# One core, four graph and expert layers: four clears, a dropped store, a dispatch in 16 bits, later bias loads

**Trace summary.** One profiled execution on the slowest core, in us unless ns is written; L12 is line 12 of the kernel. 1 busy time (PEld: TensorE's weight loads), 2 busy tenths in 40 slices (PEclk: granted clock), 3 DMA queues, 4 the chain that ended last, 5 costly groups with the idle time before them and its releaser, 6 DMA issues. The chain is left out here.

```text
span 2778.1 us, 49420 instructions
## 1 busy us (share of the span) xinstructions
PE 2120.4 (76%) x10310; PEld 1620.8 (58%) x10311; DVE 1889.0 (68%) x5294; ACT 939.2 (34%) x2244; POOL 1481.3 (53%) x1278
## 2 busy tenths in 40 slices
PE   4487887787786178999997777888778885679990
PEld 2465655665564156777775345555555554479990
DVE  5587888888888453333543947888988887654446
ACT  0022222222221042222233216777777771113232
POOL 0288888888887301777630017777777760025540
PEclk8587888888887586999998788999999998679995
DMA  7567777777777621223123547777777773532225
GB/s 253 128 90 103 121 109 111 108 116 114 108 120 98 136 94 51 41 70 72 37 87 105 180 144 219 209 206 214 214 205 213 220 197 110 185 114 70 70 66 190
DMA packets 257866, 368.03 MB, mean 132 GB/s; under 512 B 36662, under 2 KB 199493, under 8 KB 257477
## 3 DMA queue, kind: packets, MB, share of 16 engines
q0 software_dynamic: 109808, 194.70, 35.1%
q1 hardware_dynamic: 128021, 141.48, 16.7%
q10 hardware_dynamic: 19904, 30.41, 3.1%
HBM read 250.65 MB, written 115.83 MB: 132 GB/s over the span
## 5 line engine op out<-in xcount | busy, mean ns | idle before, releaser
L991 POOL DMA_INDIRECT sum_tab<-Vs,spot x416 | 662.8, 1593 | 175.2 <-issue 103.7
L2412 POOL DMA_INDIRECT KV<-kv_tab,iS x448 | 446.8, 997 | 157.3 <-issue 129.9
L897 PE MATMUL psV<-XN,Bs 128*128 x832 | 301.6, 466 | 98.6 <-issue 92.3
L2613 PE MATMUL psO<-msg,hot 128*128 128x264 f32 x896 | 238.8, 412 | 91.5 <-DVE agg L2527 68.7
L897 PEld LDWEIGHTS psV<-XN,Bs 128*128 128x128 f32 x832 | 149.1, 216 | 224.7 <-issue 217.0
L2600 PE MATMUL psQ<-Qs,hotT 128*128 x904 | 235.1, 400 | 47.5 <-issue 28.4
L2613 PEld LDWEIGHTS psO<-msg,hot 128*128 128x128 f32 x896 | 169.8, 199 | 143.3 <-issue 117.8
L966 ACT COPY Vs<-psV 128x512 f32<-128x512 f32 x208 | 121.7, 585 | 317.2 <-PE psV L897 169.7
L2600 PEld LDWEIGHTS psQ<-Qs,hotT 128*128 128x128 f32 x904 | 164.5, 197 | 105.6 <-issue 83.2
L1378 POOL DMA_INDIRECT ST<-h_tab,src x192 | 182.9, 953 | 58.5 <-issue 58.5
L907 PE MATMUL psR<-fall,same 128*128 128x1 f32 x832 | 144.3, 308 | 67.0 <-DVE same L751 67.0
(11 more groups left out here) (593 smaller groups left out, 4322.5 us busy)
## 6 DMA issues: line engine op xcount, KB each, us to landing
lowB<-low_tab SPq DMA_DIRECT2D x30, 512.0 KB
sum_tab<-zeros ACTq DMA_DIRECT2D x52, 256.0 KB, 3.0
kb_room<-key_rows SPq DMA_DIRECT2D x104, 128.0 KB, 3.6
parts<-sum_tab SPq DMA_DIRECT2D x20, 640.0 KB
ye_tab<-Ye SPq DMA_DIRECT2D x20, 640.0 KB, 3.5
Y<-ye_tab SPq DMA_DIRECT2D x20, 640.0 KB
lowB<-sort_tab SPq DMA_DIRECT2D x23, 384.0 KB, 6.3
keyB<-sort_tab SPq DMA_DIRECT2D x22, 384.0 KB
```

Source lines behind the costliest of these rows:

```text
L897: ins = nc.tensor.matmul(psV[:, r % 2, x, :], Bs[:, q % 2, 2 * h + x, :], XN[:, bass.ds(t, 1), :].rearrange("p a d -> p (a d)"), start=Tru ...
L991: pool.indirect_dma_start(out=sum_tabs[k], out_offset=bass.IndirectOffsetOnAxis(ap=spot[:, s, u:u + 1], axis=0), in_=Vs[:, j % VR, :], in_ ...
L2412: pool.indirect_dma_start(out=KV[:, s, u, :], out_offset=None, in_=kv_tab, in_offset=bass.IndirectOffsetOnAxis(ap=iS[:, s, u:u + 1], axis= ...
L2613: ins = nc.tensor.matmul(psO[:, x // 2, 0:AW], hot[:, QU * slot + x, :], msg[:, (k - 1) % 2, x, :, :].rearrange("p h c -> p (h c)"), start ...
```

**Old kernel.**

| | us |
|---|---|
| median of 3 runs | 2781.28 |
| lowest, highest | 2776.77, 2782.31 |
| the profiled execution | 2779.93 |
| its span, first to last instruction | 2778.1 |

**Reference program.**

```python
x = x + gnn0(layernorm(x), src, dst, edge_weight, ...)   # 50000 weighted edges, segment sum
x = x + ffn0(layernorm(x)[None], ...)[0]                  # gates by graph attention, 4 experts
x = x + gnn1(layernorm(x), src, dst, ...)                 # attention over the same edges
x = x + ffn1(layernorm(x)[None], ...)[0]                  # 16 experts, two for each row

def ffn1(x, gate_w, gate_b, w1, b1, w2, b2, gamma, beta):
    topk_vals, topk_idx = top_k(x @ gate_w + gate_b, 2)
    topk_w = softmax(topk_vals)
    h = relu(einsum('bsh,ehf->bsef', x, w1) + b1)
    expert_out = einsum('bsef,efh->bseh', h, w2) + b2
    y = x + sum(topk_w * expert_out[topk_idx])
    return (y - mean(y)) / sqrt(var(y) + eps) * gamma + beta
```

**Patch.** Four edits. The 52 clears become four, one for each table; the source is `zeros`, broadcast 13 times. The store of `XN` is dropped, and its semaphore. In the dispatch the one-hots are held in 16 bits; the name of a row becomes two numbers that 16 bits hold exactly, the tile's number (up to 49) and the row in it plus 1 (up to 128), side by side in one product of 128 columns; afterwards they are put together. In the sparse experts SP waits for the first four gathers before it loads beta and b2.

```diff
@@ items_phase, ACT
                         for k in range(NTAB):
-                            for z in range(ZP):
-                                act.dma_start(sum_tabs[k].rearrange("(p z j) f -> p z (j f)", p=P, z=ZP)[:, z, :], zeros[:, :]).then_inc(blank, 16)
+                            act.dma_start(sum_tabs[k].rearrange("(p z j) f -> p z (j f)", p=P, z=ZP),
+                                          zeros[:, :].unsqueeze(1).broadcast_to([P, ZP, SUM_ROWS // P // ZP * D])).then_inc(blank, 16)
@@ items_phase, SP
-                        for g in range(NG):
-                            sp.wait_ge(normed, (g + 1) * GT)
-                            sp.dma_start(table_rows(xn_table)[:, group(g), :], XN[:, group(g), :]).then_inc(stored, 16)
-                        sp.wait_ge(stored, 16 * NG)
                         sp.wait_ge(k_out, 64)
@@ gnn0_phase, POOL
-                        pool.wait_ge(blank, 16 * NTAB * ZP)
+                        pool.wait_ge(blank, 16 * NTAB)
@@ dispatch_phase
-                name = sb("name", [P, 2, NT])
+                tile_n, row1 = sb("tile_n", [P, 2, NT]), sb("row1", [P, 1])
-                hot_row = within(2 * HB * P).rearrange("p (s u e) -> p s u e", s=2, e=P)
-                hot_col = within(2 * HB * KB).rearrange("p (s u k) -> p s u k", s=2, k=KB)
+                hot_row = within(HB * P).bitcast(BF16).rearrange("p (s u e) -> p s u e", s=2, e=P)
+                hot_col = within(2 * HB * KB).bitcast(BF16).rearrange("p (s u n k) -> p s u n k", s=2, n=2, k=KB)
@@ dispatch_phase, PE
-                                ins = nc.tensor.matmul(psV[:, 0:KB], hot_row[:, g % 2, u, :], hot_col[:, g % 2, u, :],
+                                ins = nc.tensor.matmul(psV[:, 0:2 * KB], hot_row[:, g % 2, u, :], hot_col[:, g % 2, u, :, :].rearrange("p n k -> p (n k)"),
@@ dispatch_phase, DVE
-                            c.inc(v.tensor_scalar(name[:, n, :], k128[:, :], iota_part[:, 0:1], float(n * NP + 1), ALU.add, ALU.add))
+                            c.inc(v.tensor_scalar(tile_n[:, n, :], iota_free[:, 0:NT], float(n * NT), None, ALU.add))
+                        c.inc(v.tensor_scalar(row1[:, :], iota_part[:, :], 1.0, None, ALU.add))
...
-                            c.seq(v.tensor_tensor(hot_col[:, g % 2, :, :], iota_free[:, 0:KB].unsqueeze(1).broadcast_to([P, HB, KB]), wide(side(1), KB), ALU.is_equal))
-                            c.seq(v.tensor_tensor(hot_col[:, g % 2, :, :], hot_col[:, g % 2, :, :], wide(names, KB), ALU.mult))
+                            c.seq(v.tensor_tensor(hot_col[:, g % 2, :, 1, :], iota_free[:, 0:KB].unsqueeze(1).broadcast_to([P, HB, KB]), wide(side(1), KB), ALU.is_equal))
+                            c.seq(v.tensor_tensor(hot_col[:, g % 2, :, 0, :], hot_col[:, g % 2, :, 1, :], wide(numbers, KB), ALU.mult))
+                            c.seq(v.tensor_scalar(hot_col[:, g % 2, :, 1, :], hot_col[:, g % 2, :, 1, :], row1[:, 0:1], None, ALU.mult))
...
-                        c.seq(v.tensor_copy(named[:, :], psV[:, 0:KB]))
+                        c.seq(v.tensor_copy(named[:, :], psV[:, KB:2 * KB]))
+                        c.seq(v.scalar_tensor_tensor(named[:, :], psV[:, 0:KB], float(P), named[:, :], ALU.mult, ALU.add))
@@ sparse_experts_phase, SP
+                        for s in range(S):
+                            sp.wait_ge(x_in[s], 16)
                         sp.dma_start(bet[:, :], f1_beta.partition_broadcast(P)).then_inc(beta_in, 16)
```

More of the change, by code:

```diff
@@ L223, in _, with items_phase @@
                             c.seq(v.tensor_scalar(tile[:, :], iota_free[:, :], iota_part[:, :], None, op))
-        def items_phase(srcI, dlI, wI, tile_row, key_rows, nbrU, dlN, tile_u, goal_rows, zeros, XN, xn_table):
+        def items_phase(srcI, dlI, wI, tile_row, key_rows, nbrU, dlN, tile_u, goal_rows, zeros, XN):
             ctx, sb, ps, sem = phase()
@@ L257, in items_phase @@
                 x_in = [sem(f"x_in{g}") for g in range(NG)]
-                row_st, stats, rooted, inverse, normed, stored = (sem(n) for n in ("row_st", "stats", "rooted", "inverse", "normed", "stored"))
+                row_st, stats, rooted, inverse, normed = (sem(n) for n in ("row_st", "stats", "rooted", "inverse", "normed"))
                 group = lambda g: slice(g * GT, (g + 1) * GT)
@@ L2086, in _ @@
                         side = lambda x: part[:, x, :, :].rearrange("p n t -> p (n t)")
-                        names = name[:, :, :].rearrange("p n t -> p (n t)")
+                        numbers = tile_n[:, :, :].rearrange("p n t -> p (n t)")
                         for g in range(NG):
@@ L2969, in bass_gnn_moe_kernel @@
                         XN = keep_sb(g_ctx, "XN0", [P, NT, D])
-                        items_phase(srcI, dlI, wI, tile_row, key_rows, nbrU, dlN, tile_u, goal_rows, zeros, XN, xn_tab)
+                        items_phase(srcI, dlI, wI, tile_row, key_rows, nbrU, dlN, tile_u, goal_rows, zeros, XN)
                         sort_start_phase(f0_edges[1, :], f0_edges[0, :], keyC, loC, hiC, carriedC)
```

**Outcome.** The kernel now needs 0.64% less time.

| | us | runs |
|---|---|---|
| before, median | 2781.66 (2775.27 to 2782.31) | 6 |
| after, median | 2759.09 (2756.83 to 2770.65) | 6 |
| after / before | 0.9936, interval 0.9917 to 0.9956 | |
| profiled run before | 2779.93, span 2778.1 | 1 |
| profiled run after | 2758.53, span 2756.5 | 1 |

What follows compares the result with a forecast made beforehand. No engine bounds it throughout: barrier-separated phases, with waits in the opening, dispatch and sparse experts' head. 23.5 + 3.7 - 0.5 = 26.7 us off 2779.93 leaves 2753.2; the before median lies 1.35 higher, so 2754.5 us, range 2746.5 to 2769.5.

Steps and rivals of the forecast that it cites:

- Part 1: Opening: four clears instead of 52 free ACT at 45.1 us, so DVE resumes at 45.6 instead of 61.36, 15.8 us earlier.
- The W2r rows: Four large DMAs on ACT's queue: the fourth issue ended at 2429.7, when the second transfer had landed; basis for ACT's release.
- second rival: Opening: each large clear holds ACT until its own end, so the release doesn't come; 12.7 us gained, 2768.6 us; chance 0.13.
- first rival: Opening: broadcast clears run on fewer DMA engines, landing near 635 us; kernel slower, some 3300 us; chance 0.03.
- Part 2: Opening: without the rows' store, the goals' store lands in 4 us, next phase at 60.3; with Part 1 23.5 us.
- The 0.8 us for the next phase's loads: Next phase's first loads share DMA engines with the clears' last 2.7 us: 0.8 us back (0 to 2).
- Part 3: Dispatch in 16 bits: 6.0 us of DVE waits for PE go, 2.05 and 0.25 are added: 3.7 us gained (-0.25 to 4.65).
- third rival: Dispatch: the mixed multiplication is slow and DVE's extra work eats the wait; 2758.5 us; chance 0.07.
- Part 4: Sparse experts' head, biases behind the first gathers: 0.5 us lost, ends -2.3 and +2.1.
- The clock I named: Sparse experts: PE idles until the additions end; if its clock falls back, next blocks run at 1.2 GHz: 0 to 2 us.
- A third size: Sparse experts: the 2048 KB of b2 need some 7.2 us to land, by 2473, before the additions end at 2475.7.
- The 3 us that the forecast named for an untouched phase: Phases in between: one longer or shorter by more than 3 us would make the sum wrong without any step being so.

Runs made afterwards that it cites:

- store dropped alone: The kernel before with only the first store of the normed rows dropped, clears, dispatch and biases unchanged: 0.9969 of before (0.9953 to 0.9984).
- two clears later: The changed kernel with two of the four clears issued by ACT in the next phase, behind its first loads: 0.9947 of before (0.9929 to 0.9965).
- the clears earlier: The changed kernel with two clears issued once x has landed, biases at once, beta's additions between the blocks: 0.9914 of before, median 2753.49 us.
- the run with this part alone: The kernel before with only the dispatch in 16 bits: 0.9996 of before (0.9985 to 1.0007).
- the run repeated: The changed kernel once more with no edit: 0.9941 of before (0.9920 to 0.9963).
- the thirty products: The changed kernel plus 30 unread 128 x 128 matrix products where TensorE idles during beta's additions: 0.9924 of before (0.9905 to 0.9942).
- beta first: The changed kernel with beta's load issued at once and only b2 behind the gathers: 0.9941 of before (0.9922 to 0.9959).

**Why the prediction held, and where its sum was off.**

**Part 1, the release: right, 1.3 us off.** The W2r rows said that the fourth issue returns when the second transfer has landed; forecast 45.1, measured 46.4, with the second clear's landing at 44.9. DVE resumed 14.6 us earlier, not 15.8. The second rival (each issue held until its own end) fell with that. ACT's issuing fell from 35.84 to 21.64 us for the same bytes, and the engine's next work came that much earlier. The Trainium skill calls the time saved on the issuing engine usually small beside the DMA ("DMA: Bandwidth & Descriptors", "Issuing engines are not separate DMA queues"); here it was 14.2 us beside the transfer's 39, and two square roots stood behind the issues. The first rival fell too: the broadcast clears moved 375 to 383 GB/s, so the new dimension of 13 confined nothing.

**Part 2, the landing of the goals' store: the step that failed.** I took 4 us, with 5 as the upper end "if its small packets wait for the clears". It took 7.5 us, as long as the clears took; alone it takes 2.9 (store dropped alone, two clears later). The 3.0 us that I leaned on are the landing of small clears, issued one every 0.69 us, so that some four were under way; when the goals' store was issued at 56.32, the last large clear still had 7.4 us to go. The sum had the number for it: the last clear was put at 63.0, and beside clears the goals' store landed with the last of them (63.8 and 63.7; with the clears earlier 60.6 and 59.9). With 1.1 us of barrier behind 63.0 that is 64.1; 64.86 was measured. The 0.8 us for the next phase's loads, on the other hand, didn't come: by 64.86 nothing was left under way, and DVE waits 3.1 us for the loads as before. Parts 1 and 2 gave 19.7 us instead of 23.5. Part 2 alone gave 10.1 for a forecast of 9.5.

**Part 3: right.** 3.6 us against 3.7, and 3.65 in the run with this part alone. The new tensor_scalar took 0.386 us against 0.38 from its two neighbours, the multiplication stayed at 0.825, DVE's waits for TensorE went, and the third rival with them.

**Part 4: mis-sized.** 0.5 us lost was the forecast, 2.7 the measurement in the profiled run, 1.65 in the run repeated. Two terms. Beta's addition began 8.2 us after the fourth gather's issue instead of 6.9; over the runs with both biases behind all four gathers it was 6.0 to 8.2, so 6.9 was a fair middle and this run at its end. What varied was beta's landing: 5.3 us behind its issue in the profiled run, 3.1 in the run repeated, for 3.6 in the sum; why was not followed. The clock I named, with 0 to 2 us, and then took almost nothing; the pair that differs by the thirty products alone puts it at 1.5 us. And the profiled run of before was one of those that kept it. A third size cost nothing in the changed kernel and held DVE for 3.4 us in the run with beta first: b2 was to land 7.2 us after its issue and took 8 to 10.

**The sum.** 26.7 was forecast; 4 us fewer in the opening, 2 fewer at the sparse experts and 1 more from phases in between make 21.6. That is one pair of executions, and a lucky one: by the ratios the changed kernel saves 17.8 us in its first set of runs and 16.4 in its second (10 to 22), and the four parts put in one at a time add up to 8.6 + 8.1 + 1.1 - 2.8 = 15.0. So the saving was forecast too large by some 9 to 12 us; the steps above explain 6 of them, the rest was not found, and that the median came within 4.6 us of the forecast is in part luck. The 3 us that the forecast named for an untouched phase were too few: gnn0 alone differed by 9.8 us between two executions of one kernel, and the times of the changed kernel's second set of runs reach from 2751.7 to 2771.9.

**What to carry to other kernels.**

When a long transfer is issued in fewer pieces, the issuing engine can be free with the last ones still under way (here the last two of four); what was stored afterwards and waited for landed when those bytes had, so look for a stretch where the DMA engines are idle and start the bytes there rather than later. Taking loads out of a head so that TensorE can start earlier is worth nothing if TensorE then idles for want of the same loads: here its clock fell each time and the next blocks paid. A part worth 3 us is proved in its own stretch, at its first and last instruction, when untouched phases move by 10.

**What the runs showed of the hardware.**

- Four DMAs of 3.4 MB from one engine's queue: the first two issues took 0.6 and 2.4 us, the third came back 1.2 us and the fourth 1.5 us after the landing of the first and the second.
- A store of 448 rows of 512 B from SP, issued with 7.4 us of ACT's clears still to land, landed with the last of them, 7.5 us after its issue; with the clears long landed or not yet issued it took 2.9 us.
- TensorE's granted clock: with 4.7 to 7.1 us idle ahead of them, 16 products of 128 x 128 took 3.5 to 3.8 us, partly or wholly at the lower level, 1.2 GHz; with the stretch filled they took 1.95 at 2.4 GHz. With 1.5 to 1.8 us idle they took 2.05 (three profiles), with 1.9 and 2.0 us 3.5 and 3.6 (one each).
- A multiplication with one factor and the result in 16 bits and the other factor in 32 took as long as with all in 32 bits, 0.82 us for 128x640, and a tensor_scalar wholly in 16 bits 0.39 us.
